# Two transformer layers on one core: stack loads in halves, and new places for the maxima's transposes, a weighing and the down projection

**Trace summary.** One profiled execution on the slowest core, in us unless ns is written; L12 is line 12 of the kernel. 1 busy time (PEld: TensorE's weight loads), 2 busy tenths in 40 slices (PEclk: granted clock), 3 DMA queues, 4 the chain that ended last, 5 costly groups with the idle time before them and its releaser, 6 DMA issues. The chain is left out here.

```text
span 1180.2 us, 37303 instructions
## 1 busy us (share of the span) xinstructions
PE 1130.0 (96%) x13132; PEld 809.1 (69%) x13132; DVE 952.5 (81%) x2399; ACT 815.2 (69%) x1793; POOL 588.1 (50%) x1131
## 2 busy tenths in 40 slices
PE   3999999999999999999999998999999999999995
PEld 2466677677777777777666676777777777777664
DVE  4878888888888888888886777889889998888753
ACT  2278767777777777767766666777777777777672
POOL 4433233232333323233232666777777777777662
PEclk9999999999999999999999999999999999999998
DMA  5865443434434343443424234445454555454400
GB/s 148 215 154 143 101 109 87 114 84 104 101 86 117 89 103 94 94 108 83 115 69 115 71 97 94 111 116 122 119 122 117 128 128 124 112 126 118 98 17 18
DMA packets 113707, 126.06 MB, mean 107 GB/s; under 512 B 15697, under 2 KB 103922, under 8 KB 104306
## 3 DMA queue, kind: packets, MB, share of 16 engines
q1 hardware_dynamic: 113090, 123.41, 43.2%
q10 hardware_dynamic: 432, 0.27, 0.1%
HBM read 84.32 MB, written 37.75 MB: 103 GB/s over the span
## 5 line engine op out<-in xcount | busy, mean ns | idle before, releaser
L593 ACT ACTIVATE probs<-b 128x512 f32<-128x512 f32 x896 | 530.0, 597 | 279.3 <-PE b L1097 275.1
L783 DVE TENSOR_REDUCE negmax<-a 128x2 f32<-128x512 f32 (+1 forms) x896 | 600.8, 682 | 126.4 <-PE a L1074 118.3
L1074 PE MATMUL a<-kstack,qstack 72*128 72x256 bf16 (+1 forms) x2048 | 353.5, 265 | 12.9 <-DMA kstack<-parts_scratch 9.3
L1097 PE MATMUL b<-qstack,kstack 75*128 75x256 bf16 (+1 forms) x2048 | 344.4, 259 | 2.2 <-ACT probs L593 1.8
L1074 PEld LDWEIGHTS a<-kstack,qstack 72*128 72x128 bf16 x2048 | 174.2, 99 | 123.2 <-DVE negmax L783 49.2
L1120 PE MATMUL o<-probs,vpad 128*32 128x256 f32 (+1 forms) x4096 | 246.7, 358 | 2.1 <-POOL probs L461 2.1
L461 POOL TENSOR_SCALAR_AFFINE_SELECT probs<-probs 128x256 f32<-128x256 f32 (+1 forms) x384 | 184.4, 489 | 80.9 <-ACT probs L593 77.8
L1097 PEld LDWEIGHTS b<-qstack,kstack 75*128 75x128 bf16 x2048 | 182.2, 97 | 27.4 <-ACT probs L593 5.3
L472 POOL TENSOR_TENSOR resid<-qk,parts 128x512 f32<-128x512 f32 x64 | 76.1, 1189 | 187.8 <-ACT parts L642 187.7
L1120 PEld LDWEIGHTS o<-probs,vpad 128*32 128x32 f32 x4096 | 109.3, 109 | 81.0 <-issue 16.2
L1071 PE MATMUL a<-mask,ident_bf 128*128 128x256 bf16 (+1 forms) x384 | 119.4, 311 | 2.2 <-DMA kstack<-parts_scratch 2.2
(11 more groups left out here) (137 smaller groups left out, 1684.5 us busy)
## 6 DMA issues: line engine op xcount, KB each, us to landing
qstack<-parts_scratch SPq DMA_DIRECT2D x192, 192.0 KB
kstack<-parts_scratch SPq DMA_DIRECT2D x192, 192.0 KB
parts_scratch<-parts SPq DMA_DIRECT2D x64, 384.0 KB, 2.6
parts_scratch<-parts SPq DMA_DIRECT2D x64, 128.0 KB, 2.5
out_dram<-x_sb SPq DMA_DIRECT2D x32, 128.0 KB, 7.0
x_sb<-in_x_dram SPq DMA_DIRECT2D x7, 512.0 KB, 4.2
qstack<-maxT SPq DMA_DIRECT2D x64, 24.0 KB
w_late<-in_w_late_dram SPq DMA_DIRECT2D x2, 672.5 KB, 5.7
```

The costliest lines, as they stand in the source:

```text
L593: nc.scalar.activation(probs[:, layer.probs_at(it.n, c), :], bank_b[c % 2][:, :], ACT.Exp)\
L783: nc.vector.tensor_reduce(out=negmax[:, it.n % 2, qt, heads[0]:heads[-1] + 1], in_=bank_a[c % 2][:, :].rearrange("p (h k) -> p h k", k=key ...
L1074: mm = nc.tensor.matmul(ps[:, i * keys:(i + 1) * keys], qstack[0:KROWS, it.n, h * T + qt * P:h * T + qt * P + P], kstack[0:KROWS, it.n, h ...
L1097: mm = nc.tensor.matmul(bank_b[c % 2][:, i * nq:(i + 1) * nq], kstack[0:KROWS + MROWS, it.n, h * T + kt * P:h * T + kt * P + P], qstack[0: ...
```

**Old kernel.**

| | before |
|---|---|
| median of 3 runs | 1186.52 us (1184.45 to 1187.06) |
| profiled execution, its own time | 1181.86 us |
| its span in the profile | 1180.2 us |
| granted TensorE clock, mean | 0.994 |
| TensorE matmul (PE) busy | 1130.0 us, 96% |
| TensorE weight load (PEld) busy | 809.1 us, 69% |
| VectorE (DVE) busy | 952.5 us, 81% |
| ScalarE (ACT) busy | 815.2 us, 69% |
| GpSimd (POOL) busy | 588.1 us, 50% |

**Reference program.**

```python
x = x + attention0(layernorm(x))        # softmax(q k^T / sqrt(8)) v, 16 heads, all keys
x = x + adapters0(layernorm(x))         # base + adapter of the expert with the smallest
                                        # reconstruction loss of its 8 autoencoders
x = x + attention1(layernorm(x))        # rotary q and k, causal softmax
x = x + mix1(layernorm(x))              # sigmoid(xr W_r^T) * (relu(xk W_k^T)^2 W_v^T)
```

**Change tried.**

- The six stack loads of a sequence become twelve, each of one half of the heads, with a semaphore of its own for each half; the first `a` chunk of each half waits for its half. What waited for all six loads waits for both semaphores.
- In layer 0 the transposes of the maxima (TMAX) move from position 5 to 2, ahead of the Gram products, and from bank `m0` to `m1`; ScalarE's move of them goes from position 6 to 2. The waits for free banks of the projections of queries and keys, of the values, and of the transposes of the output are changed to match.
- In layer 0 the weighing of the first block of values moves from position 6 to 5; the others stay at 10 and 14, and those of layer 1 at 5, 8 and 11.
- In layer 0 the down projection of the adapter (F_DOWN) moves from position 15 to 14.

```diff
+HALF = H * T // 2
-        self.parts_stored, self.stacks_loaded = sem("parts_stored"), sem("stacks_loaded")
+        self.parts_stored = sem("parts_stored")
+
+        self.stacks_loaded = [sem("lower_stacks_loaded"), sem("upper_stacks_loaded")]
...
+        self.weighed_at = {5: 0, 8: 1, 11: 2} if causal else {5: 0, 10: 1, 14: 2}
...
-    dict(F_GRAM=2, TX=1, LAST_PV=2, F_TX=3, QK=4, TMAX=5, F_LOSS=5, TOUT=7, F_UP=8, TBACK=10,
-         F_H=11, Y=12, V=13, F_DOWN=15, PV_AFTER=3, M_KR=None, M_TX=None, M_V=None,
+    dict(TX=1, TMAX=2, F_GRAM=2, LAST_PV=2, F_TX=3, QK=4, F_LOSS=5, TOUT=7, F_UP=8, TBACK=10,
+         F_H=11, Y=12, V=13, F_DOWN=14, M_KR=None, M_TX=None, M_V=None,
...
-         F_HID=0, MOVE_X=2, OUT=3, F_MOVE_X=4, MOVE_Q=5, MOVE_K=6, SWAP=5, MOVE_MAX=6, ROUND1=7, ROUND2=9, MOVE_BACK=10,
+         F_HID=0, MOVE_X=2, MOVE_MAX=2, OUT=3, F_MOVE_X=4, MOVE_Q=5, MOVE_K=6, SWAP=5, ROUND1=7, ROUND2=9, MOVE_BACK=10,
...
-        def max_bank(S):
-            return (m0 if S.kind() == 0 else m1)[0:NPART * H, 0:T // 2].bitcast(BF16)
+        max_bank = m1[0:NPART * H, 0:T // 2].bitcast(BF16)
...
-                return bass.AP(ap.tensor, ap.offset, [[H * T, NPART * HD], [1, H * T]])
+                return bass.AP(ap.tensor, ap.offset + half * HALF, [[H * T, NPART * HD], [1, HALF]])
...
-                for third in range(NPART):
-                    rows = slice(third * NPART * HD, (third + 1) * NPART * HD)
-                    sp.dma_start(qstack[rows, it.n, :], stack_rows(it.n, 0)).then_inc(sig.stacks_loaded, 16)
-                    sp.dma_start(kstack[rows, it.n, :], stack_rows(it.n, NPART + third))\
-                        .then_inc(sig.stacks_loaded, 16)
+                for half in range(2):
+                    heads = slice(half * HALF, (half + 1) * HALF)
+                    for third in range(NPART):
+                        rows = slice(third * NPART * HD, (third + 1) * NPART * HD)
+                        sp.dma_start(qstack[rows, it.n, heads], stack_rows(it.n, 0, half))\
+                            .then_inc(sig.stacks_loaded[half], 16)
+                        sp.dma_start(kstack[rows, it.n, heads], stack_rows(it.n, NPART + third, half))\
+                            .then_inc(sig.stacks_loaded[half], 16)
...
-                if c == 0:
-                    pe.wait_ge(sig.stacks_loaded, it.count(16 * NLOADS))
                 qt, heads, keys = layer.a_chunks[c]
+                if qt == 0 and heads[0] % (H // 2) == 0:
+                    pe.wait_ge(sig.stacks_loaded[heads[0] // (H // 2)], it.count(16 * NLOADS))
...
+                if S.kind() == 0 and S.item(CARRY):
+                    pe.wait_ge(S.item(CARRY).layer.sig.maxT_ready, S.item(CARRY).count())
                 m1_free_of_hidden(S)
                 m1_free_of_update(S)
...
-                if S.kind() == 0:
-                    if S.item(DONE):
-                        pe.wait_ge(S.item(DONE).layer.sig.normed, S.item(DONE).count())
-                    pe.wait_ge(sig.maxT_ready, it.count())
-                else:
-                    m0_free_of_ffn(S)
-                    if S.mix(-3):
-                        pe.wait_ge(m_xnT_ready, S.mix(-3).count())
+                if S.item(PROJECT):
+                    pe.wait_ge(S.item(PROJECT).layer.sig.xnT_ready, S.item(PROJECT).count())
+                m0_free_of_ffn(S)
+                if S.kind() == 0 and S.item(DONE):
+                    pe.wait_ge(S.item(DONE).layer.sig.normed, S.item(DONE).count())
+                if S.mix(-3):
+                    pe.wait_ge(m_xnT_ready, S.mix(-3).count())
...
-                    pe.wait_ge(head.layer.sig.xnT_ready, head.count())
-                    m0_free_of_ffn(S)
+                    m1_free_of_update(S)
+                    m1_free_of_hidden(S)
...
-                    pe.wait_ge(S.item(CARRY).layer.sig.maxT_ready, S.item(CARRY).count())
+                    pe.wait_ge(S.item(PROJECT).layer.sig.xnT_ready, S.item(PROJECT).count())
+                    m0_free_of_ffn(S)
...
+                    if S.kind() == 0 and p == at["TMAX"] and S.item(CARRY):
+                        transpose_max(S.item(CARRY), S)
                     if p == at["F_GRAM"] and S.ffn(-4):
                         f_gram(S.ffn(-4))
                     if p == at["LAST_PV"] and done:
                         weigh(done, done.layer.NK - 1)
-                    if it:
-                        for k in range(it.layer.NK - 1):
-                            if p == it.layer.block_last[k] + at["PV_AFTER"]:
-                                weigh(it, k)
+                    if it and p in it.layer.weighed_at:
+                        weigh(it, it.layer.weighed_at[p])
...
-                    if p == at["TMAX"] and S.item(CARRY):
+                    if S.kind() == 1 and p == at["TMAX"] and S.item(CARRY):
                         transpose_max(S.item(CARRY), S)
```

More of the change, by code:

```diff
@@ L163 @@
     dict(TX=0, F_DOWN=1, F_GRAM=1, F_TX=2, M_V=2, LAST_PV=2, QK=3, F_LOSS=3, V=4, TOUT=6, TMAX=7, F_UP=8, M_TX=8,
-         TBACK=10, M_KR=9, F_H=10, Y=11, PV_AFTER=3,
+         TBACK=10, M_KR=9, F_H=10, Y=11,
          M_STATS=0, STATS=1, F_STATS=1, M_CENTRE=4, F_MOMENTS=2, M_GATE=3, M_MIXED=6, F_EXPERT=4, COSINES=5,
@@ L176 @@
          M_STATS=0, M_MIXED=1, M_CENTRE=3, M_GATE=4, M_DELTA=0, M_RSTD=1, M_SQUARE=0, M_ACT=2, M_MOVE_X=4,
-         M_KR=1, M_V=2, M_TX=3, PV_AFTER=3),
+         M_KR=1, M_V=2, M_TX=3),
 )
@@ L331, in _, with stack_rows @@
         def _(sp):
-            def stack_rows(n, first):
+            def stack_rows(n, first, half):
                 ap = scratch[n, first, :, :]
-                return bass.AP(ap.tensor, ap.offset, [[H * T, NPART * HD], [1, H * T]])
+                return bass.AP(ap.tensor, ap.offset + half * HALF, [[H * T, NPART * HD], [1, HALF]])
             def load_stacks(it):
@@ L352, in load_stacks @@
                 if last:
-                    sp.wait_ge(last.layer.sig.stacks_loaded, last.count(16 * NLOADS))
-                    sp.sem_inc(apart, 1)
-                for third in range(NPART):
-                    rows = slice(third * NPART * HD, (third + 1) * NPART * HD)
-                    sp.dma_start(qstack[rows, it.n, :], stack_rows(it.n, 0)).then_inc(sig.stacks_loaded, 16)
-                    sp.dma_start(kstack[rows, it.n, :], stack_rows(it.n, NPART + third))\
-                        .then_inc(sig.stacks_loaded, 16)
+                    for loaded in last.layer.sig.stacks_loaded:
+                        sp.wait_ge(loaded, last.count(16 * NLOADS))
+                        sp.sem_inc(apart, 1)
+                for half in range(2):
[6 more added lines that the diff above has]
+                            .then_inc(sig.stacks_loaded[half], 16)
             def carry_max(it):
@@ L393, in store_parts @@
                 if old:
-                    sp.wait_ge(old.layer.sig.stacks_loaded, old.count(16 * NLOADS))
-                    sp.sem_inc(apart, 1)
+                    for loaded in old.layer.sig.stacks_loaded:
+                        sp.wait_ge(loaded, old.count(16 * NLOADS))
+                        sp.sem_inc(apart, 1)
                 for slot, first, count in ((0, 0, 2 * NPART), (2 * NPART, NPART, NPART - 1)):
@@ L742, in step @@
                     if p == at["MOVE_MAX"] and S.item(CARRY):
-                        move_max(S.item(CARRY), max_bank(S))
+                        move_max(S.item(CARRY), max_bank)
                     if p == at["F_MOVE_X"] and S.ffn(-3):
@@ L1189, in transpose_max @@
                 head = S.item(PROJECT)
-                ps = max_bank(S)
                 if S.kind() == 0:
-                    pe.wait_ge(head.layer.sig.xnT_ready, head.count())
-                    m0_free_of_ffn(S)
+                    m1_free_of_update(S)
+                    m1_free_of_hidden(S)
                 elif head:
@@ L1205, in transpose_max @@
                     mm = nc.tensor.transpose(
-                        ps[:, t * P:(t + 1) * P],
+                        max_bank[:, t * P:(t + 1) * P],
                         mparts[:, it.n % 2, t, :, :].rearrange("p a h -> p (a h)"), w["ident_bf"][:, :])
```

**Predicted.** TensorE, busy 1130.0 of 1180.2 us and running in program order, was taken to set the time. From 1186.5 us, plus 4 for 32 layer-0 steps, minus 2.5 for the first loads, gave about 1188 us, range 1174 to 1197.

**Outcome.** The kernel now needs 0.88% more time.

| | before | after |
|---|---|---|
| median of 5 runs | 1187.06 us (1184.45 to 1188.98) | 1197.31 us (1195.88 to 1199.48) |
| ratio, 95% interval | | 1.0088 [1.0067, 1.011] |
| span of the profiled execution | 1180.2 us | 1197.7 us |
| layer-0 step, down projection to down projection | 18.64 us | 19.06 us |
| layer-1 step | 15.59 us | 15.67 us |

The change made the kernel slower by 0.88%, about 10 us (8 to 13 by the interval). The profiled executions differ by more, 17.5 us; part of that is TensorE's clock, told at the end.

The account below looks back on a forecast made before the run.

Parts of the forecast that it names:

- two terms that every layer-0 step pays: Layer-0 step costs: plus 0.45 us for TensorE's wait and about 0.15 us lost elsewhere.
- the wait: Position 2, layer 0: TensorE reaches the transposes before GpSimd's split of the maxima ends and waits 0.4 to 0.5 us.
- the loss elsewhere: Layer-0 step, no place given: about 0.15 us lost besides the wait for the split.
- The arrival of TensorE: At position 2's transposes: about 2.35 us after the previous step's last score, with the down projection's 0.58 us gone.
- the end of the split: GpSimd's split of the maxima: ends 2.72 us after the last score of the step before.
- The saved width changes: Positions 14 and 5, layer 0: grouping narrow-output matmuls saves two switches of 0.25 us each, 0.50 us a step.
- The fill: First score's start: split loads let it begin on half the data, taking 2.5 us off 9.3 us waited once.
- the loads' price: SyncE's queue: the added stack loads fill more of it, but it has room; no time was charged.
- The other side that was named: Position 2: split comes in time, switches save 0.45 us in each of 32 steps, about 1171 us; faster was given 0.36.

**Why the prediction came out just short.**

The forecast was 1188 us, 1174 to 1197, leaning to slower; measured were 1197.31 us. The direction and the mechanism, a wait of TensorE that eats up what the move saves, were as forecast. The sizes were not: a net loss of 1.5 us was forecast and 10 us came, since two terms that every layer-0 step pays were put too low.

**The main cause.** TensorE works in program order, and at position 2 of a layer-0 step it now waits for GpSimd's split of the maxima, which the transposes there need: 0.60 us in each of 26 matmul waits, 0.64 us by the weight loads. With the transposes put behind the Gram products and the last weighing, and nothing else altered, the step fell from 19.06 to 18.41 us and the kernel from 1197.31 to 1180.24 us. So the wait is worth more than the whole loss of 10 us; without it the changed kernel is faster than the kernel before (ratio 0.9956). With the transposes left first and only the down projection put back between the last score and position 2, the kernel took 1183.74 us: the wait needs both moves.

**The step that failed: the wait was put at 0.4 to 0.5 us, and the loss elsewhere at 0.15 us.** The arrival of TensorE was forecast at 2.35 us after the last score of the step before and would have been about 2.32 (308.83 with the 0.21 us of the narrower output, from 306.71); the end of the split was forecast at 2.72 us and came at 2.73. Of the 0.37 us between them the forecast made 0.4 to 0.5. The way from the end of the split to the first weight load behind it takes 0.23 us (309.44 to 309.67), so the wait was 0.64. That the arrival came out is in part luck: the time from the last score to the next fell from 1.12 to 0.35 us, 0.77 less where 0.58 were taken off, and the next two scores gave 0.18 back. This is most of the second miss, the loss elsewhere, for which the forecast showed no row: 0.27 us, of which 0.18 at positions 0 and 1 and 0.09 at others. At positions 0 and 1 the down projection no longer spreads the scores, and VectorE takes four maxima without a gap (2.48 us from 307.15); that the scores wait for these is read from the trace and was not tried by itself. Together the step was to grow by 0.1 us and grew by 0.42. Over 32 steps the difference is 10 us, about the distance from 1188 to 1197.

**The saved width changes: right in sum.** Forecast were 0.50 us a step, from two changes between wide and narrow outputs that grouping makes needless, 0.25 each. The grouped losses and weighing saved 0.30 (0.52 less the 0.22 of the transposes that left), the grouped down projection 0.20; between the weighing (32 columns of output) and the down projection (64) 0.41 us of idle weight load are still there. That every narrow output pays on entering and leaving, as the forecast had it, is not so for the transposes (48 columns): in the kernel before they followed the losses (1 column) and went before a score (128) with no idle weight load listed at either end, 0.22 us in all. The Trainium skill's page "TensorEngine Tiling (Array Packing)", section Key Properties, says that changing the tiling mode drains TensorE. If the width of the output sets that mode, which no run tried, the traces agree in part: there is 0.21 us of idle weight load before narrow products that follow wide ones and 0.41 us between the two narrow widths behind the weighing, but none around those transposes.

**The fill: near, and the loads' price was left out.** Forecast were 2.5 us off the wait for the first stacks. It fell from 9.3 to 6.0 us, and the first `b` scores started 3.1 us earlier (50.85 against 53.93). The halved loads alone, put into the kernel before, measured 1180.49 us against 1185.55. But the added loads, which were to cost nothing, come with a layer-1 step of 15.67 us in place of 15.59, alone as in the change: about 2 us in some 25 steps.

**The other side that was named did not come, but its sizes are a lesson.** Had the split come in time with the changes of width saved in full, 1171 us were forecast (its own terms, 0.45 us in 32 steps and 2.5 us of the fill off 1186.5, make 1169.6). With the wait removed the kernel took 1180 us: a step of 18.41 us is 0.23 below the 18.64 of before, not 0.45, since the 0.27 us lost elsewhere stay when the wait goes.

**The sum.** 0.42 us in 32 steps is 13.4 us; less 3 us of the fill, plus about 2 us of layer 1, makes about 12 us, within the 8 to 13 us measured. It is rough: 0.42 us is the growth of the 23 steps of layer 0's even part, and the four behind them grew by 0.3 to 0.9 us each.

**What to carry to other kernels.**

When a waiting operation moves earlier on an in-order engine, compare its arrival with the end of the whole chain that feeds it, the last hand-over between engines included; here 0.23 us of hand-over was a third of the wait. Before moving work away, ask what it covered: the down projection of 0.57 us was what let VectorE and GpSimd finish, and moving it and the consumer at once cost 0.64 us a step. With the down projection back the early transposes found the split ready but for 0.05 us, and with the transposes last at position 2 the moved down projection cost no wait. Inside a group of operations that belong together, put the one with the latest input last: that order alone was worth 17 us here.

**What the runs showed of the hardware that was not expected.**

TensorE's clock fell once in the middle of the profiled execution after the change. The stretches of that profile (us, busy time of PE, PEld, DVE, ACT and POOL, granted clock, DMA share, GB/s):

```profile
720.00:730.00 10.00, 8.92 (x98) 6.61 (x96) 7.85 (x19) 6.00 (x13) 5.87 (x14) 1.00 0.49 119
730.00:740.00 10.00, 8.78 (x58) 6.21 (x60) 4.06 (x12) 4.86 (x12) 4.23 (x7) 0.66 0.09 24
```

In 730 to 740 us the mean granted clock was 0.66, so part of the stretch ran at 1.2 GHz instead of 2.4, and the pairs of weight loads of the scores took 0.36 us where they take 0.21. The fall began while TensorE stood idle for 1.45 us ahead of the mix products of layer 1, from 729.71 to 731.16: the clock was 1.00 in 729 to 730 us and 0.50 in 731 to 732. From these products to the next ones 22.35 us passed. In the kernel with the halved loads alone it was 19.48 us, with an idle time of 1.46 us at the same place and no fall there. So the fall is worth about 3 us here. The kernels with the transposes last and with the down projection back had it at that place too (22.53 and 22.56 us); what decides was not tried. The mean clock of the runs after the change was 0.989 in two and 0.993 to 0.994 in three, and this is part of why the two profiled spans differ by more than the medians.
